# Two matmuls instead of three for the last chunk of a split product

**Profile.** The page is one execution under the profiler, slowest core; times in us unless marked ns, Lnnn a source line. Parts: engine busy times, 40 slices in busy tenths (PEclk is TensorE's granted clock), DMA queues, the critical chain, the costliest instruction groups (busy, mean ns, idle before and its releaser), DMA issues.

```text
span 1333.1 us, 22862 instructions
## 1 busy us (share of the span) xinstructions
PE 1276.0 (96%) x6430; PEld 1041.9 (78%) x6430; DVE 1005.4 (75%) x2962; ACT 950.7 (71%) x3106; POOL 947.0 (71%) x988
## 2 busy tenths in 40 slices
PE   2599999999999999999999999999999999999997
PEld 1477888888888888788888888888888888888776
DVE  2089888668896688968897688966898688867870
ACT  3167888667885788857886688857888578866881
POOL 7778888767886678957897679866889245544462
PEclk9699999999999999999999999999999999999998
DMA  6145566634664446653666346644466526653441
GB/s 234 37 107 130 111 133 149 127 78 99 144 145 91 96 98 147 132 117 67 137 144 127 79 99 144 146 88 99 98 146 134 115 61 137 143 124 77 92 86 33
DMA packets 68395, 151.70 MB, mean 114 GB/s; under 512 B 18360, under 2 KB 23744, under 8 KB 68012
## 3 DMA queue, kind: packets, MB, share of 16 engines
q0 software_dynamic: 28416, 86.47, 35.1%
q1 hardware_dynamic: 39540, 63.29, 16.5%
q10 hardware_dynamic: 312, 0.48, 0.1%
HBM read 10.22 MB, written 0.00 MB: 8 GB/s over the span
## 4 chain that ended last, share of the span: by engine, by line
PE 90%; ACT 4%; POOL 3%; issue 1%; DVE 1%; DMA 1%; SPq 0%; DVEq 0%; POOLq 0%
PE part L744 22%; PE part L748 21%; PE part L745 20%; PE ps_top L767 5%; PE ps_x L727 4%; PE ps_x L724 4%; PE ps_x L725 4%; PE ps_misc L758 3%; POOL gathered L306 3%; ACT terms L484 2%; PE ps_top L779 2%; ACT pair_sums L466 1%; PE ps_top L788 1%; PE ps_misc L695 1%; PE ps_misc L712 1%
## 5 line engine op out<-in xcount | busy, mean ns | idle before, releaser
L484 ACT ACTIVATE terms<-part,x_t 128x128 f32<-128x128 f32 x2560 | 702.1, 407 | 276.4 <-PE part L748 275.1
L630 DVE SCALAR_TENSOR_TENSOR terms<-part,x_t,terms 128x128 f32<-128x128 f32 x2304 | 643.7, 343 | 151.6 <-PE part L748 141.3
L744 PE MATMUL part<-w_hi,x_hi 128*128 128x512 f32 (+1 forms) x1280 | 512.4, 400 | 0.9 <-ACT x_hi L459 0.5
L748 PE MATMUL part<-w_hi,x_lo 128*128 128x512 f32 (+1 forms) x1280 | 498.2, 389 | 0.0
L745 PE MATMUL part<-w_lo,x_hi 128*128 128x512 f32 (+1 forms) x1280 | 497.7, 389 | 0.0
L306 POOL DMA_INDIRECT gathered<-in_tbl,ids x312 | 347.1, 1112 | 72.1 <-issue 55.1
L744 PEld LDWEIGHTS part<-w_hi,x_hi 128*128 128x128 f32 x1280 | 241.1, 188 | 60.9 <-DVE terms L630 12.0
L748 PEld LDWEIGHTS part<-w_hi,x_lo 128*128 128x128 f32 x1280 | 240.6, 188 | 51.2 <-DVE x_lo L607 0.3
L745 PEld LDWEIGHTS part<-w_lo,x_hi 128*128 128x128 f32 x1280 | 241.6, 189 | 45.6
L327 POOL TENSOR_TENSOR terms<-terms 128x640 f32<-128x640 f32 x128 | 200.1, 1574 | 48.3 <-DVE prods L594 38.8
L594 DVE TENSOR_TENSOR prods<-x_shifted,x 117x512 f32<-117x512 f32 (+1 forms) x224 | 159.9, 714 | 10.7 <-DMA x_shifted<-x 10.3
(11 more groups left out here) (61 smaller groups left out, 915.1 us busy)
## 6 DMA issues: line engine op xcount, KB each, us to landing
terms<-terms POOLq DMA_DIRECT2D x128, 640.0 KB, 6.2
x_shifted<-x SPq DMA_DIRECT2D x634, 78.0 KB
gathered<-in_tbl,ids POOLq DMA_INDIRECT x312, 2.4
x<-x SPq DMA_DIRECT2D x62, 78.0 KB
pair_sums<-in_w SPq DMA_DIRECT2D x1, 2496.0 KB, 9.7
w<-in_w SPq DMA_DIRECT2D x1, 2496.0 KB
wt<-in_wt SPq DMA_DIRECT2D x1, 768.0 KB
wt<-in_wt SPq DMA_DIRECT2D x1, 512.0 KB
```

What stands on the lines that cost most here:

```text
L484: ins = act.activation(terms[p][q][:, unit(i), :], part[:, k * H:(k + 1) * H], ACT.Copy, scale=x0_t[n % 2][:, 2 * p + q, j:j + 1])
L630: dve.scalar_tensor_tensor(out=total, in0=parts[group_of(n, p, c, q) % PARTS][:, k * H:(k + 1) * H], scalar=x0_t[n % 2][:, 2 * p + q, j:j ...
L744: pe.matmul(out, hi, w1_hi[:, f, :], start=True, stop=False)
L748: pe.matmul(out, lo, w1_hi[:, f, :], start=False, stop=True).then_inc(s_part, 1)
```

**Old kernel.**

| what | value |
|---|---|
| time, median of three | 1335.48 us (1335.01 to 1335.82) |
| profiled execution: time / span | 1334.93 us / 1333.1 us |
| TensorE matmul busy | 1276.0 us, 96% of the span |
| VectorE / ScalarE / GpSimd busy | 75% / 71% / 71% |
| mean granted TensorE clock | 0.986 |
| chain that ended last | TensorE 90%, ScalarE 4%, GpSimd 3% |
| the three matmul lines of layer 0, share of the chain | 4% each |
| fold transfer of 640 KB, issue to landing | 6.2 us (median of 128) |

**Task.**

```python
def _cin_layer(X0, Xi, W, b):
    H = W.shape[0]
    F0_, Fi = (X0.shape[1], Xi.shape[1])
    Wr = W.reshape(H, F0_, Fi)
    return jnp.einsum('hjk,bjd,bkd->bhd', Wr, X0, Xi) + b[None, :, None]
X0 = embedded_features          # (1024, 39, 16)
Xi = X0
for W, b in Ws:                 # three layers, H = 128
    Xi = _cin_layer(X0, Xi, W, b)
    res.append(Xi.sum(axis=2))
z = jnp.concatenate(res, axis=1)
h = jnp.concatenate([z, dense_ctx], axis=1)
h = jnp.maximum(h @ W_top1 + b_top1, 0.0)
h = jnp.maximum(h @ W_top2 + b_top2, 0.0)
y = h @ W_top3
```

**Modification.** The last chunk takes its first shift once more as a third group of 39 rows, so all products, high parts and loads have 117 rows. With shifts 18 and 19, the weights become high(18), high(19), low(18) for the first matmul and high(18), high(19), low(19) for the second; the second takes on its right side low products of both shifts and the high products of shift 19. These 39 high rows are copied across partitions by a transfer in every block, issued by ScalarE. Two transfers and a VectorE copy at the start arrange the weights.

```diff
+LAST0 = CHUNKS0 - 1
+PAIRED = NF * (SHIFTS - 3 * LAST0)
 def shifts0(c):
-    return range(3 * c, min(3 * c + 3, SHIFTS))
-def rows0(c):
-    return NF * len(shifts0(c))
+    return range(3 * c, 3 * c + 3) if c < LAST0 else (3 * c, 3 * c + 1, 3 * c)
+def low_rows0(c):
+    return ROWS0 if c < LAST0 else PAIRED
...
+            sp.wait_ge(s_w0lo, 1)
+            sp.dma_start(w0_hi[PAIRED:ROWS0, LAST0, :].bitcast(F32), w0_lo[0:NF, LAST0, :].bitcast(F32)).then_inc(s_w0moved, 16)
+            sp.dma_start(w0_lo[PAIRED:ROWS0, LAST0, :].bitcast(F32), w0_lo[NF:PAIRED, LAST0, :].bitcast(F32)).then_inc(s_w0moved, 16)
...
             def high(m, c):
-                r = rows0(c)
-                act.activation(prods_hi[k % 2][0:r, :], prods[k % 2][0:r, :], ACT.Copy).then_inc(s_high, 1)
+                act.activation(prods_hi[k % 2][:], prods[k % 2][:], ACT.Copy).then_inc(s_high, 1)
+                if c == LAST0:
+                    act.wait_ge(s_high, k + 1)
+                    act.dma_start(prods_lo[k % 2][PAIRED:ROWS0, :].bitcast(F32),
+                                  prods_hi[k % 2][NF:PAIRED, :].bitcast(F32)).then_inc(s_highmoved, 16)
...
             def low(m, c):
-                r = rows0(c)
+                r = low_rows0(c)
...
+            dve.wait_ge(s_w0moved, 32)
+            dve.tensor_copy(w0_lo[0:PAIRED, LAST0, :], w0_hi[0:PAIRED, LAST0, :]).then_inc(s_w0last, 1)
...
             def layer0(m, c):
-                pe.matmul(ps_x1[:], w0_hi[0:r, c, :], prods_hi[k % 2][0:r, :], start=(c == 0), stop=False)
-                pe.matmul(ps_x1[:], w0_lo[0:r, c, :], prods_hi[k % 2][0:r, :], start=False, stop=False)
-                pe.wait_ge(s_low, k + 1)
-                pe.matmul(ps_x1[:], w0_hi[0:r, c, :], prods_lo[k % 2][0:r, :], start=False,
-                          stop=(c == CHUNKS0 - 1)).then_inc(s_l0, 1)
+                pe.matmul(ps_x1[:], w0_hi[:, c, :], prods_hi[k % 2][:], start=(c == 0), stop=False)
+                if c < LAST0:
+                    pe.matmul(ps_x1[:], w0_lo[:, c, :], prods_hi[k % 2][:], start=False, stop=False)
+                    pe.wait_ge(s_low, k + 1)
+                    pe.matmul(ps_x1[:], w0_hi[:, c, :], prods_lo[k % 2][:], start=False, stop=False).then_inc(s_l0, 1)
+                else:
+                    pe.wait_ge(s_low, k + 1)
+                    pe.wait_ge(s_highmoved, 16 * (m + 1))
+                    pe.matmul(ps_x1[:], w0_lo[:, c, :], prods_lo[k % 2][:], start=False, stop=True).then_inc(s_l0, 1)
```

More of the change, by code:

```diff
@@ L151, in build @@
         s_w0lo = sem("w0_lo_ready")
+        s_w0moved = sem("w0_last_low_rows_moved")
+        s_w0last = sem("w0_last_high_rows_copied")
+        s_highmoved = sem("last_products_hi_moved")
         s_bsum = sem("bias_sums_ready")
@@ L591, in product @@
                     dve.wait_ge(s_low, k - 1)
-                r = rows0(c)
                 g, blk = divmod(m, BLOCKS)
-                dve.tensor_tensor(prods[k % 2][0:r, :], x0_shifted[0:r, k % SLOTS, :],
-                                  x0[g % 2][0:r, blk * COLS:(blk + 1) * COLS], ALU.mult).then_inc(s_prods, 1)
+                dve.tensor_tensor(prods[k % 2][:], x0_shifted[:, k % SLOTS, :],
+                                  x0[g % 2][:, blk * COLS:(blk + 1) * COLS], ALU.mult).then_inc(s_prods, 1)
             def low(m, c):
@@ L815, in _ @@
             pe.wait_ge(s_w0lo, 1)
+            pe.wait_ge(s_w0moved, 32)
+            pe.wait_ge(s_w0last, 1)
             for c in range(CHUNKS0):
```

**Predicted.** TensorE's gapless matmuls were taken to set the pace: 1335.5 - 7.4 (matmuls removed) + 2.5 (stalls in 24 blocks) + 1.5 (first block) = 1332 us, range 1327 to 1344.

**Effect.** Run time went up by 9.8%.

The changed kernel takes 1466.32 us (median of four, 1464.62 to 1470.32) against 1335.24 us before in the same comparison: 1.0984 times as long, 95% interval 1.0971 to 1.0997. The prediction was 1332 us, range 1327 to 1344.

The account below looks back on a forecast made before the run.

Parts of the forecast that it names:

- What the packing saves: TensorE, layer 0, last chunk of each of 32 blocks: one matmul of 0.23 us fewer, 7.4 us off the chain.
- What ScalarE pays: ScalarE, every block: issuing one row copy holds it about 0.8 us, which falls into its own waits.
- How long the transfer takes: New path to the last layer-0 matmul: 2.3 to 3.4 us from ScalarE's end to the landing of the 39 rows.
- 0.1 us of stall in 24 blocks: TensorE's wait for the 39 rows in the blocks not free of waiting, about 2.5 us in all.
- The slack of 2.95 us: Block without top-layer work: from ScalarE's end at 639.23 to the matmul that becomes last at 642.18.
- The lower end: Transfer of the 39 rows: 2.3 us from ScalarE's end to the landing.
- The upper end: Transfer of the 39 rows: 3.4 us to the landing where the 640 KB folds, issued 4 us earlier, still move.
- The landing of 1.9 us: Profile before the change: the only small load with a landing time took 1.9 us, used for the transfer's estimate.
- The rival that I named: Transfer lands 0.6 us late behind the folds in 24 blocks: 14 us, time 1343; slower by over 0.2% got 0.32.

**Why the prediction was wrong.**

The measured outcome, 131 us slower, has one main cause: in 25 of 32 blocks TensorE stands still until the 39 rows have landed, 104.8 us in all, because the transfer is issued while two 640 KB folds fill the DMA engines, with SyncE's loads of shifted rows queued beside them. With nothing waiting for the landing, and the transfer still issued, the kernel took 1329.4 us; with the two folds of a block's first half left out the waits for the transfer fell to 1.4 us, and with the shifted loads cut to an eighth of their bytes to 50.1 us. Of the 136.9 us between 1466.3 and 1329.4 the waits are 104.8; the other 32 go mostly with the lower clock that TensorE is granted after standing still. Zero-weight matmuls in 15 of the waiting blocks kept TensorE busy and the mean clock at 0.983 in place of 0.952: they and the waits that were left took 109 us, and yet the kernel was 23.7 us faster.

- **What the packing saves.** I took 32 matmuls at 0.23 us, 7.4 us. With nothing waiting for the landing the kernel was 5 us under the kernel before, less than the 7.4 us but on the forecast side.
- **What ScalarE pays.** I said that its issue falls into its own waits. That held: the issue takes 0.81 us in each block, and the kernel in which nothing waits for the landing, which still pays it, is faster than the kernel before.
- **How long the transfer takes: the step that failed.** I estimated 2.3 to 3.4 us from ScalarE's end to the landing, and 0.1 us of stall in 24 blocks. The slack of 2.95 us held: with the two folds left out the matmul came about 2.9 us after the issue in most blocks, without waiting. The lower end is right where no fold is in the way: 2.5 us from issue to matmul in the first block, and 2.5 to 3 us where the folds were put behind the transfer. The upper end was not a bound at all: with the folds ahead, the matmul came 7.5 to 10.8 us after the issue in the 15 blocks that waited longest, and the 24 waits behind the first block's were (104.8 - 1.3) / 24 = 4.3 us on average. I had seen that the folds were issued 4 us earlier and put them down as about 1 us; SyncE's loads, which move in the same stretch in 15 of the blocks, I left out. The profile before could have told me more. The slack that I counted lay from 639.2 to 642.2 us, and the windows of the kernel before (granted clock, DMA share and GB/s last) have no DMA time left there until 642:

```profile
636.00:638.00 2.00, 2.00 (x11) 1.61 (x10) 1.90 (x5) 1.44 (x6) 1.21 (x3) 1.00 1.03 205
638.00:640.00 2.00, 2.00 (x10) 1.66 (x9) 1.64 (x6) 1.71 (x5) 1.84 (x3) 1.00 1.03 205
640.00:642.00 2.00, 2.00 (x11) 1.60 (x10) 1.56 (x5) 1.96 (x8) 1.28 (x3) 1.00 1.02 205
```

The landing of 1.9 us that the estimate started from, called the only one of a small load, was not the only one either: the list of DMA issues of the kernel before has longer ones (median us to landing last).

```profile
ident<-in_ident SPq DMA_DIRECT2D x1, 64.0 KB, 4.1
bias<-in_b SPq DMA_DIRECT2D x1, 64.0 KB, 3.5
bias<-in_b SPq DMA_DIRECT2D x2, 0.5 KB, 3.7
...
own<-in_own_row SPq DMA_DIRECT2D x1, 4.0 KB, 3.9
```

That the lower end came out all the same, from the shortest of these landings, is partly luck.

- **Sharing or waiting in line.** About 1 us for the folds would fit a small transfer that is served in between a large one's packets. In a block without shifted loads in flight, from 703 to 706 us, 135 packets of the folds moved and none of the transfer's 52, issued at 703.35; and a transfer of one eighth of the bytes kept 94.1 of the 104.8 us of waiting. It waits for what is ahead of it to drain. The shifted loads add to that: cut to an eighth, they left 50.1 us. By themselves they do no harm: with the two folds left out and all loads in place 1.4 us of waiting stayed, and in six blocks where the folds had been issued 7.9 to 9.1 us ahead all 52 packets moved within 2.5 us of the issue, though the loads were moving. The Trainium skill, "DMA: Bandwidth & Descriptors", section "Queues, rings and completion order", has each DMA engine take turns between its queues, a packet at a time; an early landing would follow for a transfer of few packets, and this trace shows a late one, so the measurement decides. Why the packets did not take turns here stays open: order of arrival fits the rows, but was not tested by itself.
- **The rival that I named.** I wrote that the transfer might land 0.6 us late behind the folds in 24 blocks and the time be 1343 us. The mechanism is the one that came; its size was 4.3 us a wait, seven times as much: 0.9 to 2.2 us in the eight blocks with the loads standing still, about 6 us in the 15 where they moved too. It also left out that a standstill of this length is paid twice, once in waiting and once in the clock: from 618.7 to 622 us the granted clock is 0.50, and layer-1 matmuls follow each other at 0.43 us there, against 0.23.

Putting the folds behind the transfer is no way out as tried: the waits for it went, but ScalarE waited 37.4 us for folds and VectorE 35.8 us for loads, and the kernel took 1411.8 us.

**What to carry to other kernels.**

A transfer that is put on the path of the pacing engine has to be costed by the DMA share of the very stretch in which it is issued: where the windows showed a share near 1.00, it landed only when the backlog had drained (7.5 to 10.8 us from issue to use in the worst blocks here, against 2.5 us with no fold in flight), and an eighth of its bytes took nearly as long. Where the folds had been issued 7.9 to 9.1 us ahead and not 3.5 to 5.1, its packets moved within 2.5 us in six of seven blocks. Compare the slack with that time, not with the landing of a lone transfer. A wait of several microseconds on TensorE also costs the matmuls behind it; here most of 32 us on top of 104.8.

**What the runs showed of the hardware.**

- A 78 KB transfer on ScalarE's queue moved no packet while the accumulating folds held the DMA engines at a share of 1.02 to 1.08; 9.8 KB waited nearly as long (94.1 us in all against 104.8). The loads on SyncE's queue, whose issue had begun ahead of the transfer, did move beside the folds (87 packets from 610 to 614 us, with 156 of the folds).
- With no fold in flight and a DMA share below 0.4, 78 KB took 2.51 us from issue to the matmul behind it. The Trainium skill, "DMA: Bandwidth & Descriptors", section "Anatomy of one DMA — SWDGE (gpsimd) path", gives about 2.0 us and bytes over 436 GB/s for a GpSimd transfer; by that an estimate for 78 KB is 2.2 us, and the trace is near it though ScalarE issued it.
- After standing still for 5.44 us TensorE was granted 0.50 of its clock for about 3 us. With 26 matmuls of zero weights in each of 15 such waits the mean clock was 0.983 in place of 0.952.
